# Sigmoid, search and choice of a gate moved to later places in the bodies of a fused attention and mixture-of-experts kernel

**Trace summary.** The page is one execution under the profiler, slowest core; times in us unless marked ns, Lnnn a source line. Parts: engine busy times, 40 slices in busy tenths (PEclk is TensorE's granted clock), DMA queues, the critical chain, the costliest instruction groups (busy, mean ns, idle before and its releaser), DMA issues. The chain is left out here.

```text
span 949.0 us, 21404 instructions
## 1 busy us (share of the span) xinstructions
PE 864.0 (91%) x5989; PEld 791.5 (83%) x5990; DVE 635.4 (67%) x1675; ACT 474.6 (50%) x880; POOL 403.0 (42%) x415
## 2 busy tenths in 40 slices
PE   6999999999889789899879999989999999999980
PEld 5778878888778678688669999989999999999980
DVE  5789885659778568578756665566565566666652
ACT  3766553253543434435357655565554455555530
POOL 3633500303243151342600656554565565655564
PEclk9999999789999999999979999999999999999995
DMA  8120000822142141230662333352343343344442
GB/s 283 63 89 1 1 1 1 269 48 55 60 114 46 70 115 22 92 90 25 214 215 67 84 93 86 84 178 54 87 89 84 87 90 91 80 80 78 93 83 48
DMA packets 68609, 83.31 MB, mean 88 GB/s; under 512 B 23088, under 2 KB 56842, under 8 KB 68400
## 3 DMA queue, kind: packets, MB, share of 16 engines
q0 software_dynamic: 25792, 39.92, 18.0%
q1 hardware_dynamic: 41392, 41.12, 13.8%
q10 hardware_dynamic: 1344, 1.31, 0.4%
HBM read 45.44 MB, written 41.55 MB: 92 GB/s over the span
## 5 line engine op out<-in xcount | busy, mean ns | idle before, releaser
L1849 PE MATMUL psUp<-eT,wup 128*128 128x256 f32 x1632 | 208.6, 289 | 10.4 <-issue 8.8
L1849 PEld LDWEIGHTS psUp<-eT,wup 128*128 128x128 f32 x1632 | 202.3, 195 | 15.6 <-issue 14.5
L1871 PE MATMUL psE<-wdn,gTh 128*128 128x256 f32 x1088 | 200.4, 286 | 0.0
L1871 PEld LDWEIGHTS psE<-wdn,gTh 128*128 128x128 f32 x1088 | 169.5, 192 | 0.0
L1871 PE MATMUL psE<-wdn,gTl 128*128 128x256 f32 x544 | 154.0, 283 | 0.0
L1929 ACT ACTIVATE ys<-yc,meta 128x256 f32<-128x256 f32 x68 | 30.9, 502 | 181.9 <-DVE yc L1996 150.5
L2113 POOL DMA_INDIRECT out<-fin,oidx x68 | 109.1, 1604 | 22.8 <-issue 16.8
L1910 ACT ACTIVATE gu<-psUp,ubias 128x256 f32<-128x256 f32 x272 | 113.4, 468 | 7.6 <-PE psUp L1849 4.7
L1975 DVE TENSOR_TENSOR gTl<-gu,gTh 128x512 fp32r<-128x512 f32 x136 | 93.8, 690 | 32.4 <-ACT gTh L1915 24.5
L2103 POOL DMA_INDIRECT shared_part<-ys,widx x68 | 70.8, 1042 | 97.6 <-ACT ys L1929 53.7
L1160 PE MATMUL psU<-h2T,su 128*128 128x512 f32 x384 | 103.9, 409 | 8.8 <-ACT gf L1254 7.8
(11 more groups left out here) (296 smaller groups left out, 1448.6 us busy)
## 6 DMA issues: line engine op xcount, KB each, us to landing
hin<-expert_in SPq DMA_DIRECT2D x36, 256.0 KB
X<-in_L_attn_x SPq DMA_DIRECT2D x8, 512.0 KB, 7.5
X<-bo_row POOLq DMA_DIRECT2D x8, 512.0 KB
shared_part<-prow SPq DMA_DIRECT2D x8, 512.0 KB, 6.0
out<-X SPq DMA_DIRECT2D x8, 512.0 KB
shared_part<-sh SPq DMA_DIRECT2D x7, 512.0 KB
raw_up<-in_L_ffn_up_w SPq DMA_DIRECT2D x3, 1024.0 KB
raw_dn<-in_L_ffn_down_w SPq DMA_DIRECT2D x3, 1024.0 KB, 10.6
```

Of the source, the lines that this page charges most:

```text
L1849: mm = nc.tensor.matmul(psU[:, c, (m % 2) * TR:(m % 2 + 1) * TR], wup[s][:, a, k, m * P:(m + 1) * P], eT[:, u, b, k], start=(n == 0), stop ...
L1871: mm = nc.tensor.matmul(psE[:, u, h * C:(h + 1) * C], (gTh, gTl)[a][:, u, m, h * P:(h + 1) * P], wdn[s][:, b, m], start=(n == 0), stop=(n ...
```

**Old kernel.**

- time, median of 3 runs: 953.24 us (952.03 to 953.36)
- profiled execution, its own time: 950.85 us
- its span: 949.0 us
- TensorE matmul busy (PE): 864.0 us, 91%
- VectorE busy (DVE): 635.4 us, 67%
- ScalarE busy (ACT): 474.6 us, 50%
- GpSimd busy (POOL): 403.0 us, 42%
- granted TensorE clock, mean: 0.958
- sigmoids L1274: 8, the first at 205.1, the last at 454.0 us

**Reference program.**

```python
# attention, out: (4096, 256)
mu = out.mean(axis=-1, keepdims=True)
var = out.var(axis=-1, keepdims=True)
out = (out - mu) * jax.lax.rsqrt(var + 1e-05) * ln_g + ln_b
out = out @ Wo.T + bo
...
x = x + ga * attention
h = _layernorm(x, axis=-1) * (1 + cb) + sb
...
scores = jax.nn.sigmoid(xf @ gate_w + bias)           # xf = h, 8 experts
top_scores, top_idx = jax.lax.top_k(scores, K)        # K = 2
top_scores = top_scores / (jnp.sum(top_scores, axis=-1, keepdims=True) + 1e-06)
...
shared = (jax.nn.gelu(xf @ sw_up + sb_up, approximate=False) @ sw_down + sb_down) * 0.1
```

**Patch.** On ScalarE, `score` moves from between `gelu(1)` and `gelu(2)` to behind the two copies of the high parts of the normalised attention output (`high(tz_mm, ...)`), ahead of `gelu(4)`. On VectorE, `best` moves from ahead of `out_norm` to behind `low_g(3)`, ahead of `x_read(0)`, and `choose` from ahead of `x_read(0)` to behind `low_g(4)`, ahead of `x_read(1)`. On TensorE, `rank` and chunk 6 change places. The last body (`not att_on`) stays as it is, and no operation is added or removed.

```diff
@@ TensorE
                 chunk(5)
                 if att_on:
                     attend(1)
+                chunk(6)
                 if ffn_on and att_on:
                     rank()
-                chunk(6)
                 chunk(7)
@@ ScalarE
                 if ffn_on:
-                    gelu(0)
-                    gelu(1)
-                    score()
-                    gelu(2)
-                    gelu(3)
+                    for m in range(4):
+                        gelu(m)
                 if first:
                     query(LATER, 0)
                 if att_on:
                     high(tz_mm, tz_hi, zT, 0)
                     high(tz_mm, tz_hi, zT, 1)
+                if ffn_on:
+                    score()
                 if first:
                     query(LATER, 1)
                     square(LATER)
@@ VectorE
                 low_g(0)
                 out_stats(1)
                 low_g(1)
-                if ffn_on:
-                    best()
                 if isinstance(g, int) and g == 1:
                     norm_read(3, NG)
                 out_norm()
@@
                     norms_inverse(1, 3)
                 low_g(3)
                 if ffn_on:
-                    choose()
+                    best()
                 x_read(0)
                 low_g(4)
+                if ffn_on:
+                    choose()
                 x_read(1)
                 x_mean()
                 low_g(5)
```

**Effect.** The kernel now needs 1.3% more time.

The kernel after takes 962.85 us (median of 18 runs) against 949.68 us before (18 runs): ratio 1.0128, 95% interval 1.0111 to 1.0144, slower by 12 to 13 us. The ratios in this document compare fast executions only, and so differ a little from the quotient of the medians printed beside them (here 1.0139).

What follows compares the result with a forecast made beforehand. VectorE's gapless stretch from the low parts of z to the turn of h was taken to bound the seven bodies. Their losses summed to about 9.4 us, taken as 8.5, giving 961.7 us, 8 in 10 between 955.5 and 966.0.

Steps and rivals of the forecast that it cites:

- two waits of TensorE: Mid-body, TensorE waits at most 7.8 us for the gelu behind sigmoid and table loads, 2.8 us before the attention output's turn.
- at the end of the stretch, ahead of the turn of h: In all seven bodies TensorE waits for VectorE before the turn of h; 0.50 us in the body shown.
- 0.8 + 2.0 + 1.7 + 0.6 + 1.7 + 0.6 + 2.0 = 9.4 us: Losses over seven bodies: 0.6 to 1.7 us at the stretch's end, 2 in two bodies whose turn was early already.
- The search's price: The search, 2.8 us on VectorE, now stands behind the attention output's turn and lengthens the stretch to the turn of h.
- slack that the forecast denied: VectorE has practically no gap from the low parts of z at 361.22 to the turn of h at 375.58.
- not by 1.1 to 2.2 us: The attention output's turn can come about 1.1 us earlier in the body shown, up to 2.2 us in others.
- The claim on the choice: On VectorE the choice keeps its length and only changes places with the first half's addition.
- The claim on the sigmoid: ScalarE's later sigmoid falls into a wait that ScalarE has anyway.

**Why the prediction was right.**

**The direction and the cause held.** The forecast was 961.7 us, slower, because moving the search behind the turn (transposition) of the attention output puts it into a stretch of VectorE's work without slack, while the turn itself can come only a little earlier. The kernel took 962.85 us, 1.28% more than before. The main cause is the search's new place: with the choice put back ahead of the first half's addition (the first `x_read`) the kernel still took 1.30% more than before, and the kernel before with nothing but a second, unused search at that place, and with sigmoid, choice and rank where they were, took 1.51% more. VectorE's stretch from the low parts of the normalised attention output (`low_z`) to the end of the second norm grew from 97.1 to 112.8 us over the seven bodies that hold an attention group and a shared-expert group.

**Why the gains did not pay.** The forecast named two waits of TensorE that would go: for the gelu behind the sigmoid (7.8 us) and ahead of the turn of the attention output (2.8 us). They did go, to 1.0 us and nothing. But TensorE's order has chunk 4's up projection ahead of the turn. VectorE finished the normalisation and then stood before `low_z` for 23.0 us in seven bodies, where it had stood for 7.7 us. Putting the turn ahead of that projection in the kernel after brought it from 1.28% to 0.38% above the kernel before, and VectorE's wait there to 10.0 us. So most of the loss is VectorE's time thrown away there, though the same swap was not tried in the kernel before: at its early place the search had run in a hole in which VectorE had little else to do.

**TensorE waited at another place than forecast.** The forecast had it wait at the end of the stretch, ahead of the turn of h. That wait fell, from 2.6 to 1.7 us. TensorE waited earlier, ahead of the down projections, for the low parts of the gelu, which stand in VectorE's order behind the search: 23.9 us, where it had been 5.5.

**The size was put too low, and the time came closer than the working.** The forecast added 0.8 + 2.0 + 1.7 + 0.6 + 1.7 + 0.6 + 2.0 = 9.4 us for the seven bodies, took 8.5 and set it on 953.24 us. The periods from one `gelu(1)` to the next grew by 0.9, -0.5, 3.0, 1.9, 4.5, 4.8 and -0.5 us, 13.9 in all. Over all runs the kernel before took 949.68 us, 3.6 us under the forecast's base, and the difference of the medians is 13.2 us. That 962.85 lies so near 961.7 is in part luck: a loss sized too low on a base that later runs put lower. Three terms were off:

- The search's price was taken as 2.8 us in the loop's four bodies, and two of the three bodies outside the loop were put among those that lose most, 2.0 us each. Those two became 0.5 us shorter. Outside the loop a search takes 1.9 us, and it fell into a wait that the forecast had not looked for. A body outside the loop in the kernel before, start us, us, idle before:

```profile
243.47 0.79 DVE L1428 MAX8 mx<-sc 128x8 f32<-128x8 f32 x4 [0.85 <-ACT sc L1274]
...
255.61 0.69 DVE L1369 TENSOR_TENSOR X<-psO,X 128x512 f32<-128x512 f32 x1 [1.14 <-PE psO L1100]
```

  Four MAX8, half of the search's steps, take 0.79 us here and 1.12 us in the loop. And the second half's addition (the second `x_read`) waits 1.14 us for TensorE, slack that the forecast denied. So the stretch grew by only 0.9 us in each of these bodies.
- In the loop the stretch grew by 3.1 to 3.4 us, not 2.8: 0.26 us of waiting for the sigmoid and 0.38 us behind the search come on top.
- The low parts of the attention output came earlier by 4.8 us in all, 0.7 us a body on average (from 1.4 us earlier to 1.0 us later), and not by 1.1 to 2.2 us.

**A term that the forecast lacked: TensorE's clock.** In one loop body of the kernel after, TensorE waits 2.98 us, until 338.40 us, for the low part of the gelu of chunk 5. Then it worked in part at half clock. Busy time and granted clock (PEclk) of that body:

```profile
core 0: us, PE busy (x) PEld busy (x) DVE busy (x) ACT busy (x) POOL busy (x), PEclk, DMA share, GB/s
334.00:338.40 4.40, 1.42 (x6) 0.80 (x5) 4.13 (x12) 0.00 (x0) 1.95 (x3) 1.00 0.00 0
338.40:340.50 2.10, 1.95 (x12) 1.66 (x12) 2.10 (x6) 1.31 (x2) 0.86 (x1) 0.80 0.36 56
340.50:343.00 2.50, 2.41 (x11) 2.41 (x12) 1.92 (x10) 0.99 (x2) 0.00 (x0) 0.50 1.15 166
343.00:346.00 3.00, 3.00 (x27) 3.00 (x27) 1.46 (x4) 0.18 (x1) 1.50 (x2) 0.99 0.08 27
```

Between 340.5 and 343 us the clock is 0.50, that is 1.2 of 2.4 GHz, and the turn of h takes 1.97 us for its eight transposes where the kernel before takes 1.09. In the loop's four bodies that turn takes 2.2 us longer in all; the way from the end of the second norm to the next `gelu(0)`, on which it lies, grew by 3.5 us over the seven bodies, a part that the forecast had at nothing. Over the seven bodies TensorE's busy time rose from 231.9 to 237.3 us for the same work and the mean granted clock fell from 0.98 to 0.95; not all of these 5.4 us are on the path, and outside the seven bodies the busy time fell by 3.3 us. The Trainium skill, page "TensorE: Matmul & The Clock Gate", section "Part 1: The HAM clock gate", names these two states of the clock, 1.2 and 2.4 GHz, set by how busy the array has been lately; the trace agrees, with 0.50 behind the wait and 1.00 ahead of it.

**The claim on the choice held only beside the search.** The forecast said that the choice merely changes places with the first half's addition. With the search late that is so for the time (1.30% with the choice put back, 1.28% without). Moved alone, with TensorE's rank behind chunk 6, it made the kernel 1.19% slower: the first half's addition then waits 1.2 to 1.5 us a body for TensorE, a wait that the choice had covered, as the late search does in the kernel after. 7.2 of those 11 us lie in the stretches that were measured; for the other 4 the cause stays open, and the rank was not moved by itself. The two losses do not add up, since only one piece of work is needed to cover that wait.

**The claim on the sigmoid held.** The forecast had the late sigmoid cost nothing. With the sigmoid put back between gelu 1 and 2 the kernel took 1.67% more than before, no less than with it late. The Trainium skill, page "ScalarE: Activation LUTs", section "What ACT_TABLE_LOAD costs", gives about 1283 ns for a load of an activation table; this trace agrees, with 1283 ns for each, and the number of loads did not change (17 in both).

**What to carry to other kernels.**

Before work of an in-order engine is moved later to let another engine go ahead, find what the first engine does in the hole that is left: if it only waits for the other engine's next piece, its time is lost, and the moved work lands in the next stretch, less what slack that has. Price the move by the wait rows on both sides of both places: a small wait at the new place is slack that swallows part of it, and a wait that the work covered at the old place comes into the open. Where one engine's order makes the hole, reorder that engine too: here the turn ahead of one projection gave back 0.9% of the 1.28%.

**What the runs showed of the hardware.**

- TensorE's granted clock was 1.00 up to the end of a wait of 2.98 us, 0.80 in the 2.1 us behind it and 0.50 in the next 2.5 us; some 24 us earlier it was 0.69 and then 0.50 in the four us behind a wait of 1.74 us. In the kernel before waits of 1.90, 1.11 and 1.10 us between 313 and 322 us left it at 1.00 until 334 us. The seven bodies' matmuls were busy 5.4 us longer in the kernel after.
- The same eight steps of the search took 1.9 us in bodies outside the loop and 2.8 us inside: 0.79 against 1.12 us for the four MAX8. In the loop every step's wait is on a register's value and a second semaphore is counted up; which of the two costs was not separated.
- The kernel before took 935.5, 949.7 and 951.5 us on three occasions, the first and the last on different chips, a spread of more than the change is worth. Two traces of it agree to 0.1 us in the sum of the seven bodies.
